# A vision tower on one core: TensorE's order within a planned slot, with the broadcast of the combine weights ahead of the attention pieces

**Profiler page.** The page is one execution under the profiler, slowest core; times in us unless marked ns, Lnnn a source line. Parts: engine busy times, 40 slices in busy tenths (PEclk is TensorE's granted clock), DMA queues, the critical chain, the costliest instruction groups (busy, mean ns, idle before and its releaser), DMA issues.

```text
span 997.3 us, 12299 instructions
## 1 busy us (share of the span) xinstructions
PE 765.4 (77%) x4874; PEld 302.6 (30%) x4874; DVE 563.2 (56%) x940; ACT 420.8 (42%) x484; POOL 214.0 (21%) x227
## 2 busy tenths in 40 slices
PE   0656866625888866877768899999899798898993
PEld 0214411214422232334454332333233233232220
DVE  0105488453366878656785665555555655566463
ACT  0102499801344644343324345445364353443441
POOL 9205477323213231110020200000000000201022
PEclk9857799965599978777858779999899899997997
DMA  9991000040000000000000000000000000000000
GB/s 246 264 255 43 1 1 1 1 85 1 0 1 1 1 1 2 1 1 1 1 1 1 1 0 1 1 1 1 0 2 1 1 1 1 1 12 1 12 11 11
DMA packets 13881, 24.04 MB, mean 24 GB/s; under 512 B 10281, under 2 KB 10839, under 8 KB 12672
## 3 DMA queue, kind: packets, MB, share of 16 engines
q1 hardware_dynamic: 7968, 15.47, 6.3%
q0 software_dynamic: 2512, 6.31, 2.5%
q10 hardware_dynamic: 3344, 1.47, 0.7%
HBM read 21.15 MB, written 2.10 MB: 23 GB/s over the span
## 4 chain that ended last, share of the span: by engine, by line
PE 42%; DVE 17%; issue 5%; ACT 4%; POOL 0%; DVEq 0%; POOLq 0%; ACTq 0%
PE PS L823 12%; PE PS L859 11%; PE PS L840 3%; DVE BIG L886 3%; ACT BIG L871 2%; PE PS L1359 2%; PE PS L1337 2%; PE PS L1388 1%; PE PS L1193 1%; PE PS L1348 1%; PE PS L893 1%; PE PS L969 1%; PE PS L855 1%; PE PS L983 1%; DVE XA L643 1%
## 5 line engine op out<-in xcount | busy, mean ns | idle before, releaser
L886 DVE TENSOR_TENSOR BIG<-BIG,PS 128x1024 f32<-128x1024 f32 x144 | 175.6, 1219 | 210.7 <-PE PS L840 188.1
L871 ACT ACTIVATE BIG<-PS,p_b 128x1024 f32<-128x1024 f32 x176 | 196.2, 1115 | 211.2 <-PE PS L823 210.7
L823 PE MATMUL PS<-XM,p_w 64*128 64x512 f32 x704 | 213.1, 678 | 10.6 <-ACT BIG L871 10.6
L859 PE MATMUL PS<-BIG,p_w 128*64 128x512 f32 x704 | 201.9, 653 | 5.8 <-DVE BIG L904 5.4
L638 POOL TENSOR_SCALAR SMALL<-SMALL 128x8 f32<-128x8 f32 x20 | 4.3, 216 | 392.4 <-DVE SMALL L634 392.3
L823 PEld LDWEIGHTS PS<-XM,p_w 64*128 64x128 f32 x704 | 61.1, 199 | 71.8 <-ACT BIG L871 41.5
L354 DVE TENSOR_TENSOR BIG<-XT,PS 128x256 f32<-128x256 f32 (+2 forms) x96 | 63.0, 726 | 27.7 <-ACT XT L318 16.9
L859 PEld LDWEIGHTS PS<-BIG,p_w 128*64 128x64 f32 x704 | 36.1, 140 | 137.7 <-issue 108.9
L328 ACT ACTIVATE BIG<-BIG 128x512 f32<-128x512 f32 (+1 forms) x64 | 74.4, 1254 | 0.0
L282 PE MATMUL PS<-BIG,p_w 128*32 128x512 f32 (+3 forms) x512 | 48.1, 480 | 29.1 <-ACT BIG L328 29.1
L392 POOL TENSOR_TENSOR BIG<-XT 128x768 f32<-128x768 f32 (+1 forms) x32 | 54.0, 1691 | 30.2 <-PE PS L282 19.1
(11 more groups left out here) (296 smaller groups left out, 1003.5 us busy)
## 6 DMA issues: line engine op xcount, KB each, us to landing
BIG<-in_x SPq DMA_DIRECT2D x8, 1568.0 KB, 21.3
p_w<-in_w POOLq DMA_DIRECT2D x2, 1024.0 KB, 51.0
p_w<-in_w POOLq DMA_DIRECT2D x3, 512.0 KB, 55.3
h_scratch<-H SPq DMA_DIRECT2D x8, 128.0 KB, 2.3
out<-H SPq DMA_DIRECT2D x8, 128.0 KB, 2.5
p_w<-in_w POOLq DMA_DIRECT2D x2, 256.0 KB, 25.3
H<-h_scratch SPq DMA_DIRECT2D x2, 256.0 KB, 5.1
H<-h_scratch ACTq DMA_DIRECT2D x2, 256.0 KB, 6.0
```

Of the source, the lines that this page charges most:

```text
L823: ins = nc.tensor.matmul(PS[:, ZB + b, :], w[f"w1_{n}"][r, c * P:(c + 1) * P], XM[r, g * 512:(g + 1) * 512], start=True, stop=True)
L859: ins = nc.tensor.matmul(PS[64 * b:64 * b + 64, YB, :], w[f"w2_{n}"][:, c, :], HW[:, k % 2, b * 512:(b + 1) * 512], start=n == 0 and c == ...
L871: nc.scalar.activation(HB[:, k % 2, :], z, GELU[n], bias=w[f"b1_{n}"][:, c:c + 1]).then_inc(s_hact, 1)
L886: nc.vector.tensor_tensor(HW[:, k % 2, :], HB[:, k % 2, :], spread_w, ALU.mult).then_inc(s_scaled, 1)
```

**Timings so far.**

- median of 3 runs: 990.92 us (990.2 to 998.08)
- the profiled execution: 999.0 us, its span 997.3 us
- TensorE matmul busy: 765.4 us (77% of the span)
- VectorE busy: 563.2 us (56%)
- ScalarE busy: 420.8 us (42%)
- GpSimd busy: 214.0 us (21%)
- share of the chain that ended last: TensorE 42%, VectorE 17%, issue 5%, ScalarE 4%
- up projection L823, 704 matmuls: 213.1 us, 678 ns each
- down projection L859, 704 matmuls: 201.9 us, 653 ns each
- broadcast L840, 224 matmuls: 45.1 us, 399 ns each
- scaling L886, 144 operations of VectorE: 175.6 us, 1,219 ns each

**Reference program.**

```python
h = _L0_tok_ref(x, L0_tok_W, L0_tok_b)
h = h + _L0_attn_ref(_layernorm(h), ...)
h = h + _L0_ffn_ref(_layernorm(h), ...)
...
h = h + _L3_attn_ref(_layernorm(h), L3_attn_Q, L3_attn_E)
h = h + _L3_ffn_ref(_layernorm(h), ...)

def _moe(tokens, router_w, w1, b1, w2, b2):
    probs = softmax(tokens @ router_w.T)
    rw, re = top_k(probs, 2)
    rw = rw / rw.sum(-1, keepdims=True)
    combine = zeros((N, E)).at[arange(N)[:, None], re].set(rw)
    out = tokens
    for e in range(E):
        h = gelu(tokens @ w1[e] + b1[e])
        out = out + combine[:, e:e + 1] * (h @ w2[e] + b2[e])
    return out
```

**Change tried.** In a slot, TensorE now issues the broadcast for step k right behind the two projections and ahead of the pieces of the other blocks. What waits for what is unchanged, and so are the order on the other engines and the plan of the slots.

```diff
@@ blocks_pe
             for t in range(SLOTS):
                 k = STEP_IN.get(t)
                 if k is not None:
                     expert_up(pe, k)
                 if t - 2 in STEP_IN:
                     expert_down(pe, STEP_IN[t - 2])
+                if k is not None:
+                    weights_spread(pe, k)
                 for thread in running:
                     thread.run(t)
-                if k is not None:
-                    weights_spread(pe, k)
```

**Effect.**

| | before | after |
|---|---|---|
| median | 990.56 us (4 runs, 989.58 to 998.08) | 960.28 us (4 runs, 958.85 to 962.62) |
| the traced execution, its span | 999.0 us, 997.3 us | 962.62 us, 960.9 us |
| TensorE matmul busy | 765.4 us | 749.0 us |
| mean granted clock of TensorE | 0.858 | 0.875 |

What follows compares the result with a forecast made beforehand. The prediction took TensorE as the busiest engine, though not full, with only its idle gaps to win: 13 us plus 3 us, less some 3 us of held-up pieces, net 13 us off 990.92, so 978 us, range 963 to 993.

Steps and rivals of the forecast that it cites:

- the gain comes back to TensorE through VectorE's program order: Slots with attention pieces: VectorE issues in order, so earlier scaling brings later masks and layer-norm operations forward; TensorE's next mask wait shrinks or vanishes.
- the slot that the prediction read: Slot at 855 us: TensorE idles 2.10 us for the attention mask; broadcast moved ahead, scaling starts some 1.5 us earlier.
- most of VectorE's 188.1 us of waiting for the broadcast was slack: VectorE ahead of the scaling: of 188.1 us waiting in all, only what comes back to TensorE as waiting counts.
- The idle terms: TensorE's idle time in two stretches, 700 to 950 us and 370 to 550 us: gains of 13 us and 3 us.
- half and "a few": Shares of TensorE's idle time taken as gain: half of 26.75 us, and a few, say 3 us, of 44.05 us.
- 26.75 us of TensorE's late idle time: Stretch from 700 to 950 us: TensorE busy for 223.25 of 250 us; half of the idle rest, 13 us, was taken.
- an earlier stretch: From 370 to 550 us: TensorE idle 44.05 us, much of it layer 2's attention and routing; gain of 3 us.
- the 3 us taken off for attention pieces: Where VectorE is late with routing, the earlier broadcast holds the attention pieces: a loss of some 3 us.
- only such gaps can be won, because no work is added or removed: TensorE from 700 to 950 and 370 to 550 us: gain can come only from its idle 26.75 and 44.05 us.
- The slower outcome: Broadcast regularly ahead of ready attention pieces: 96 waits, 0.1 us net loss each, about 1001 us; slower by over 1%, chance 0.08.

**Why the prediction was right in its mechanism and wrong in its size.**

The main cause: 30 us are gained because the broadcast ahead of the attention pieces lets VectorE scale earlier, so that TensorE, which bounds these stretches, waits less for VectorE (20.4 us less idle time from layer 1 to the last block) and runs more of its time at the full clock. With TensorE's new order kept and only VectorE's scaling held back until the pieces were done, the kernel took 994.45 us, 1.0036 of before (0.9996 to 1.0076): the gain was gone. 16.3 of the 20.4 us of idle time came back, up to 4.6 us of them in waits that the holding back itself made.

- Right: the gain comes back to TensorE through VectorE's program order. In the slot that the prediction read, the wait of TensorE for the attention mask fell from 2.10 to 0.22 us; from layer 2 to near the end, its waits for masks fell from 9.4 to 1.6 us. The Trainium skill, "PSUM — Partial Sum Buffer", section "Engine vs sequencer instructions", says that VectorE's queue is strictly first in, first out; the trace of before agrees: in this slot the layer norm's sum of squares (L634) had its input from ScalarE at 857.53 us, but VectorE idled until the scaling ahead of it could start at 859.71 us and began the sum only at 860.85 us. After the change it began 2.68 us behind the start of the down projection, before 5.87 us.
- Right: most of VectorE's 188.1 us of waiting for the broadcast was slack. The wait for the broadcast fell by 79 us, the time by 30. The wait for the activation rose by 43 us in its place, and the scaling's waits in all fell by 34 us.
- The idle terms were near, in part by luck: half and "a few" were picked and not worked out. The prediction took half of 26.75 us of TensorE's late idle time, 13 us, and 3 us from an earlier stretch, 16 together. The kernel before was traced twice, at 999.0 and at 990.89 us; against the second trace, which is like the median, TensorE's idle time fell by 20.4 us. Layer 1 gave 3.3 and the blocks behind the first of layer 2 gave 14.6, roughly the two stretches that the prediction had priced; the first block of layer 2, most of which it had left out, gave 2.5.
- Wrong: the 3 us taken off for attention pieces that the earlier broadcast would hold up. TensorE's wait ahead of the broadcast was 3.0 and 3.5 us over the whole run in the two traces of before and 3.0 us after: no loss.
- Wrong, and the largest miss: the step "only such gaps can be won, because no work is added or removed". It put the clock at nothing, although the windows read for the sum showed a granted clock of 0.95 and 0.77. The same matmuls took 9.3 us less between layer 1's first step and the last block (482.13 to 472.86 us). In the first two blocks of layer 3 the idle time fell from 15.95 to 3.93 us and the granted clock rose from 0.96 to 1.00. The Trainium skill, "TensorE: Matmul & The Clock Gate", section "What's actually happening", says that the slow clock is the default and activity releases it; the traces agree only in part. In the third block of layer 3 the clock rose from 0.89 to 0.96 with the idle time at 4.42 us before and 4.59 us after, and with the scaling held back the idle time was 4.1 us below that of before and the busy time 8.2 us above it. So the clock does not follow from the sum of the idle time, and what sets it here stays open.

So 13 us forecast, plus 4.4 us of idle time, 3 us of a loss that did not come and 9.3 us of clock, make the 29.7 us between the traces. The idle time is the firmer part (18.8 us against the first trace of before, 20.4 us against the second); the clock term is 18.1 us against the first trace and 9.3 us against the second.

- The gains of the layers do not simply add up. Changed alone, layer 3 took 0.9878, layer 2 0.9933 and layer 1 0.9968 of the time, some 22 of the 30 us together. Layer 1's own stretch became 7 us shorter, but the first block of layer 2, in the old order, then ran in the longer of the two forms that the traces of the old order show (62.1 us at a clock of 0.81 in place of 56.0 at 0.94). With layer 2 changed as well that block took 51.5 and 51.6 us. What makes the old order fall into the one form or the other was not settled.
- The slower outcome, a broadcast that regularly holds up ready pieces (about 1001 us), did not occur.

**What to carry to other kernels.**

Where an engine issues in order, put the short instruction that releases another engine ahead of longer work that can wait, and price it by the waits that come back to the bounding engine, not by the wait that it shortens. Where TensorE bounds a stretch at a granted clock below 1, give the clock a term of its own in the sum: here it was some 9 of 30 us, and it differed by as much between two executions of one kernel. Before splitting a gain by place, compare stretches between the same steps, and trace the kernel before once more if its traced execution is off the median.

**What the runs showed of the hardware.**

One and the same wait of TensorE, 2.67 us in two executions of the same kernel, cost very different amounts of clock: matmuls behind it ran at half speed for about 17 us in one (570.5 to 587 us, granted clock 0.51, with no idle time recorded between them) and for about 4 us in the other, which made 6 us of difference in one block. Three of the four traces with the old order in that block show the longer form (62.0, 62.0 and 62.1 us), one the shorter (56.0 us). The Trainium skill, "TensorE: Matmul & The Clock Gate", section "What's actually happening", says of the start of a kernel that the number of slow matmuls varies from run to run; the traces show the like behind a wait in the middle of one.
